# The residual rows of a fused attention and FFN block: summed by accumulating DMAs instead of on GpSimd

### What is the reference?

```python
D, E, I = 1024, 8, 4096                       # x: (4, 4096, 1024) f32, 16 heads
xn  = layernorm(x)                            # eps 1e-5
att = layernorm(relu(attention(xn) @ Wo + bo))
# FFN: each token goes to one expert e = argmax(xn @ Wr.T)
h   = gelu(xn @ W1[e] + b1[e])
y   = h @ Wo2 + bo2 + xn
ffn = (y - mean(y)) * rsqrt(var(y) + 1e-12) * gamma + beta
out = x + att + ffn
```

### What does the change do?

GpSimd does no arithmetic in the FFN epilogue any more. `res_scr` is filled in three steps: x is copied into it early in attention (SyncE's queue), beta is added to it by 16 accumulating DMAs in the fourth pass of attention, and the attention rows are added by 16 accumulating DMAs on GpSimd's queue where SyncE stored them before. VectorE makes x times its reciprocal deviation plus bo2 in one instruction, and adds the negative mean while it evicts `yp`. The output tile has three buffers, and the gather of the x rows of block b+2 is issued before the scatter of block b and waits only for VectorE's use of the old rows.

```diff
@@ -222,10 +222,9 @@
         st_a = ExitStack()
         xe = [sb(st_a, f"xe{j}", D, BF16) for j in range(4)]
         xeT = sb(st_a, "xeT", 7168, BF16)
-        xb = [sb(st_a, f"xb{j}", D, F32) for j in range(2)]
+        xb = [sb(st_a, f"xb{j}", D, F32) for j in range(3)]
         rb = [sb(st_a, f"rb{j}", D, F32) for j in range(2)]
         gas = sb(st_a, "gas", D, F32)
-        bes = sb(st_a, "bes", D, F32)
...
@@ -508,6 +505,11 @@
             sy.wait_ge(s_to, 16)
             sy.dma_start(out=iota, in_=iota_c[:, :]).then_inc(s_io, 16)
+            for t in range(16):
+                sy.wait_ge(s_P, 8 * t + 1)
+                sy.dma_start(out=res_scr[t * 128:(t + 1) * 128, :],
+                             in_=x_h[t * 128:(t + 1) * 128, :]).then_inc(s_rx, 16)
+
             sy.wait_ge(s_dst, 1)
             n = sy.value_load(npi[0:1, 0:1])
...
@@ -525,20 +527,13 @@
                 sy.wait_ge(s_w1c[j], 16 * 32)
             for k in range(4):
                 sy.dma_start(out=w1r[k][:, :], in_=w1bf[k]).then_inc(f_w[k], 16)
-            for tt in range(16):
-                sy.wait_ge(s_oa, tt + 1)
-                grp = 0 if tt < 5 else 1 if tt < 12 else 2
-                sy.dma_start(out=res_scr[tt * 128:(tt + 1) * 128, :], in_=rt[tt][:, :]).then_inc(s_rs[grp], 16)
-                if tt == 8:
-
-                    sy.wait_ge(s_rs[0], 16 * 5)
-                    for k in range(4, 8):
-                        sy.dma_start(out=w1r[k][:, :], in_=w1bf[k]).then_inc(f_w[k], 16)
-                    sy.dma_start(out=bo2s[:, :], in_=bo2_h[:, :]).then_inc(s_gb, 16)
+            sy.wait_ge(s_rs[0], 16 * 5)
+            for k in range(4, 8):
+                sy.dma_start(out=w1r[k][:, :], in_=w1bf[k]).then_inc(f_w[k], 16)
+            sy.dma_start(out=bo2s[:, :], in_=bo2_h[:, :]).then_inc(s_gb, 16)
             sy.wait_ge(s_op, 16)
             sy.dma_start(out=gas[:, :], in_=ga_h[:, :]).then_inc(s_gb, 16)
-            sy.dma_start(out=bes[:, :], in_=be_h[:, :]).then_inc(s_gb, 16)
             for k in range(8, NE * 16):
                 sy.wait_ge(f_Z, 2 * (k - 8) + 2)
...
@@ -558,45 +553,28 @@
                 out=xe[b % 4][:, :], out_offset=None, in_=xn_scr[:, :],
                 in_offset=bass.IndirectOffsetOnAxis(idxg[:, b:b + 1], 0)).then_inc(f_g[b % 4], 16)
-        def gp_gather_rows(ge, b):
+        def gp_gather_x(ge, b):
             if b >= 2:
-                ge.wait_ge(f_b2, b - 1)
-                ge.wait_ge(f_xa, b - 1)
+                ge.wait_ge(f_x, b - 1)
             ge.indirect_dma_start(
                 out=xg[b % 2][:, :], out_offset=None, in_=x_h[0:T, :],
                 in_offset=bass.IndirectOffsetOnAxis(idxg[:, b:b + 1], 0)).then_inc(f_xg[b % 2], 16)
+
+        def gp_gather_res(ge, b):
+            if b >= 2:
+
+                ge.wait_ge(f_o, b - 1)
             ge.indirect_dma_start(
                 out=rb[b % 2][:, :], out_offset=None, in_=res_scr[:, :],
                 in_offset=bass.IndirectOffsetOnAxis(idxg[:, b:b + 1], 0)).then_inc(f_rb[b % 2], 16)
-
-        def gp_beta(ge, b):
-            ge.wait_ge(f_rb[b % 2], 16 * (b // 2 + 1))
-            ge.wait_ge(f_xg[b % 2], 16 * (b // 2 + 1))
-            ge.tensor_tensor(out=rb[b % 2][:, :], in0=rb[b % 2][:, :], in1=xg[b % 2][:, :],
-                             op=ALU.add).then_inc(f_xa, 1)
-            ge.wait_ge(f_xa, b + 1)
-            ge.tensor_tensor(out=rb[b % 2][:, :], in0=rb[b % 2][:, :], in1=bes[:, :],
-                             op=ALU.add).then_inc(f_be, 1)
-
-        def gp_norm(ge, b):
-
-            ge.wait_ge(f_rs, b + 1)
-            if b >= 2:
-
-                ge.wait_ge(f_sc[b % 2], 16 * (b // 2))
-            ge.tensor_scalar(out=xb[b % 2][:, :], in0=xg[b % 2][:, :], scalar1=rsx[b % 2][:, :],
-                             scalar2=nmx[b % 2][:, :], op0=ALU.mult, op1=ALU.add).then_inc(f_nx, 1)
-            ge.wait_ge(f_nx, b + 1)
-            ge.tensor_tensor(out=xb[b % 2][:, :], in0=xb[b % 2][:, :], in1=bo2s[:, :],
-                             op=ALU.add).then_inc(f_b2, 1)
         def gp_scatter(ge, b):
             ge.wait_ge(f_o, b + 1)
             ge.indirect_dma_start(
                 out=y_h[:, :], out_offset=bass.IndirectOffsetOnAxis(idxs[:, b:b + 1], 0),
-                in_=xb[b % 2][:, :], in_offset=None,
-                bounds_check=T - 1, oob_is_err=False).then_inc(f_sc[b % 2], 16)
+                in_=xb[b % 3][:, :], in_offset=None,
+                bounds_check=T - 1, oob_is_err=False).then_inc(f_sc[b % 3], 16)
         def gp_ffn(ge, first):
             nxt = 4
...
@@ -612,20 +590,19 @@
                         ge.wait_ge(s_rs[0], 16 * 5)
                         ge.wait_ge(s_rs[1], 16 * 7)
                         ge.wait_ge(s_rs[2], 16 * 4)
-                        ge.wait_ge(s_gb, 48)
+                        ge.wait_ge(s_gb, 32)
                     for j in range(2):
-                        gp_gather_rows(ge, j)
+                        gp_gather_x(ge, j)
                     for j in range(2):
-                        gp_norm(ge, j)
-                        gp_beta(ge, j)
+                        gp_gather_res(ge, j)
                     while nxt < NBLK and in_order.index(("T", nxt - 4)) < in_order.index(("Y", b)):
                         gp_gather_xe(ge, nxt)
                         nxt += 1
+                if b + 2 < NBLK:
+                    gp_gather_x(ge, b + 2)
                 gp_scatter(ge, b)
                 if b + 2 < NBLK:
-                    gp_gather_rows(ge, b + 2)
-                    gp_beta(ge, b + 2)
-                    gp_norm(ge, b + 2)
+                    gp_gather_res(ge, b + 2)
         @block.gpsimd
         def _(ge):
...
@@ -668,6 +645,11 @@
                 for c in range(18):
                     ge.wait_ge(s_P, 128 * g + 7 * c + 1)
+                    if g == 3 and c < 16:
+                        if c == 0:
+                            ge.wait_ge(s_rx, 16 * 16)
+                        ge.dma_start(out=res_scr[c * 128:(c + 1) * 128, :], in_=be_h[:, :],
+                                     max_dma_last_dim=4096, accum_op=ALU.add).then_inc(s_rbe, 16)
                     i = 18 * g + c
                     if i < 96 and i % 6 == 5:
                         ge.dma_start(out=wo2bf[i // 6], in_=wo2_h[i // 6]).then_inc(s_wo2c, 16)
...
@@ -686,12 +668,18 @@
             ge.wait_ge(s_op, 4)
             for b in range(4):
                 gp_gather_xe(ge, b)
+            ge.wait_ge(s_rbe, 16 * 16)
+            for tt in range(16):
+                ge.wait_ge(s_oa, tt + 1)
+                grp = 0 if tt < 5 else 1 if tt < 12 else 2
+                ge.dma_start(out=res_scr[tt * 128:(tt + 1) * 128, :], in_=rt[tt][:, :],
+                             max_dma_last_dim=4096, accum_op=ALU.add).then_inc(s_rs[grp], 16)
             gp_ffn(ge, True)
             with ge.If(n > 1):
                 with ge.Fori(1, n) as _p:
...
@@ -1254,33 +1242,35 @@
             link(ve.bn_stats(out=bnx[:, 6:12], in_=xg[j][:, 512:1024]))
             link(ve.bn_aggr(out=mvx[:, :], in_=bnx[:, :].rearrange("p (c s) -> p c s", s=6)))
             link(ve.tensor_scalar(out=mvx[:, 1:2], in0=mvx[:, 1:2], scalar1=EPS1, scalar2=None, op0=ALU.add))
-            if b >= 2:
-                ve.wait_ge(f_b2, b - 1)
             ve_rsqrt(ve, link, rsx[j], mvx[:, 1:2])
-            ve.scalar_tensor_tensor(out=nmx[j][:, :], in0=mvx[:, 0:1], scalar=-1.0, in1=rsx[j][:, :],
-                                    op0=ALU.mult, op1=ALU.mult).then_inc(f_rs, 1)
+            link(ve.scalar_tensor_tensor(out=nmx[j][:, :], in0=mvx[:, 0:1], scalar=-1.0, in1=rsx[j][:, :],
+                                         op0=ALU.mult, op1=ALU.mult))
+            if b >= 3:
+
+                ve.wait_ge(f_sc[b % 3], 16 * (b // 3))
+            ve.scalar_tensor_tensor(out=xb[b % 3][:, :], in0=xg[j][:, :], scalar=rsx[j][:, :], in1=bo2s[:, :],
+                                    op0=ALU.mult, op1=ALU.add).then_inc(f_x, 1)
         def ve_ffn(ve, link):
             ve_x(ve, link, 0)
             for b in range(NBLK):
                 j = b % 2
+                row = xb[b % 3]
                 last = b == NBLK - 1
                 if b + 1 < NBLK:
                     ve_x(ve, link, b + 1)
-                ve.wait_ge(f_b2, b + 1)
-                if b >= 2:
-
-                    ve.wait_ge(f_o, b - 1)
+                ve.wait_ge(f_x, b + 1)
                 for h in range(2):
                     lo = h * 512
                     if last or h == 0:
                         ve.wait_ge(f_Y, b + 1 + (h if last else 0))
                         hi = lo + 512 if last else 1024
-                        ins = ve.tensor_tensor(out=xb[j][:, lo:hi], in0=yp[j][:, lo:hi],
-                                               in1=xb[j][:, lo:hi], op=ALU.add)
+                        ins = ve.scalar_tensor_tensor(out=row[:, lo:hi], in0=yp[j][:, lo:hi],
```

(30 more changed lines are left out.)

### Where does the old version spend its time?

One profiled execution on the slowest core, in us unless ns is written; L12 is line 12 of the kernel. 1 busy time (PEld: TensorE's weight loads), 2 busy tenths in 40 slices (PEclk: granted clock), 3 DMA queues, 4 the chain that ended last, 5 costly groups with the idle time before them and its releaser, 6 DMA issues.

```text
span 1840.6 us, 43623 instructions; the slowest of 8 cores (1833.6 to 1840.6 us)
## 1 busy us (share of the span) xinstructions
PE 1667.7 (91%) x15711; PEld 948.7 (52%) x15784; DVE 845.8 (46%) x1554; ACT 1328.7 (72%) x1508; POOL 339.0 (18%) x357
## 2 busy tenths in 40 slices
PE   3779998999999999999999988889799999999992
PEld 3554554554554554554554543334666666666651
DVE  5752453443443444443443443148315455565454
ACT  3659998999999999999999999977533332333210
POOL 3211000000010000000000000001314344444342
PEclk9989999999999999999999999999999999999996
DMA  8735444445554454454444447637855655556411
GB/s 226 211 68 87 82 76 70 71 74 95 91 99 72 82 88 70 70 87 70 70 71 70 71 93 168 153 58 263 291 192 196 218 188 181 193 182 206 161 53 52
DMA packets 49314, 226.24 MB, mean 123 GB/s; under 512 B 7632, under 2 KB 8272, under 8 KB 46800
## 3 DMA queue, kind: packets, MB, share of 16 engines
q0 software_dynamic: 20160, 120.08, 33.8%
q1 hardware_dynamic: 28368, 102.84, 17.3%
q10 hardware_dynamic: 576, 0.45, 0.1%
HBM read 286.25 MB, written 97.52 MB: 209 GB/s over the span
## 4 chain that ended last, share of the span: by engine, by line
PE 83%; issue 6%; DVE 4%; ACT 4%; DMA 2%; DVEq 0%; SPq 0%; POOL 0%; ACTq 0%; POOLq 0%
PE accAB L954 23%; PE sc L943 14%; PE zp L734 14%; PE yp L747 11%; PE fb L836 8%; PE fb L841 5%; PE yp L1040 3%; ACT P L1180 3%; PE fb L851 1%; DMA xt<-xseq 1%; PE fb L794 1%; PE fb L801 1%; PE tp L901 1%; ACT xnf L1145 1%; DMA xg<-xseq,idxg 1%
## 5 line engine op out<-in xcount | busy, mean ns | idle before, releaser
L1180 ACT ACTIVATE P<-sc,tiny 128x1024 bf16<-128x1024 f32 x1024 | 1059.5, 1124 | 29.6 <-PE sc L943 25.7
L954 PE MATMUL accAB<-P,V 64*128 64x512 bf16 x4096 | 626.2, 377 | 10.1 <-DVE stAB L1478 4.7
L943 PE MATMUL sc<-QT,KT 64*128 64x512 bf16 x2048 | 403.9, 378 | 53.9 <-issue 24.4
L734 PE MATMUL zp<-xeT,w1r 128*128 128x288 bf16 x2048 | 289.6, 287 | 9.7 <-ACT hT L1087 9.7
L1087 ACT ACTIVATE hT<-zp,small 128x288 bf16<-128x288 f32 (+2 forms) x256 | 120.1, 470 | 239.1 <-PE zp L734 235.2
L954 PEld LDWEIGHTS accAB<-P,V 64*128 64x128 bf16 x4096 | 224.8, 93 | 113.3 <-issue 38.0
L943 PEld LDWEIGHTS sc<-QT,KT 64*128 64x128 bf16 x2048 | 123.5, 93 | 278.5 <-issue 250.4
L747 PE MATMUL yp<-wo,hT 128*128 128x512 bf16 x1032 | 263.2, 379 | 2.9
L734 PEld LDWEIGHTS zp<-xeT,w1r 128*128 128x128 bf16 x2048 | 200.7, 98 | 103.3 <-issue 10.3
L661 POOL DMA_DIRECT2D w1bf<-w_c x128 | 63.1, 493 | 885.7 <-ACT P L1180 885.7
L836 PE MATMUL fb<-xnT,wqkv 64*128 64x512 bf16 x1344 | 214.5, 377 | 3.3 <-DVE QT L1319 0.6
(11 more groups left out here) (152 smaller groups left out, 1297.9 us busy)
## 6 DMA issues: line engine op xcount, KB each, us to landing
w1bf<-w_c POOLq DMA_DIRECT2D x128, 512.0 KB, 5.5
w1r<-w1bf SPq DMA_DIRECT2D x128, 512.0 KB, 4.5
xt<-xseq SPq DMA_DIRECT2D x32, 512.0 KB, 8.2
wo2bf<-wo_c POOLq DMA_DIRECT2D x16, 512.0 KB, 5.8
wo<-wo2bf SPq DMA_DIRECT2D x16, 512.0 KB, 5.3
res_scr<-rt SPq DMA_DIRECT2D x16, 512.0 KB, 3.3
xn_scr<-xnf POOLq DMA_DIRECT2D x16, 256.0 KB, 8.4
wqkv<-wq_c POOLq DMA_DIRECT2D x8, 256.0 KB, 7.7
```

The source lines that it names most:

```text
L734: ins = te.matmul(zp[z % 2][:, 0:CAP], w1r[k % 8][:, kc * 256 + (ic % 2) * 128:kc * 256 + (ic % 2 + 1) * 128], xeT[:, kc * XR + lo:kc * XR ...
L943: ins = te.matmul(sc[n % 2][:, h * 512:(h + 1) * 512], KT[g % 2][h * 64:(h + 1) * 64, c * 128:(c + 1) * 128], QT[g % 2][h * 64:(h + 1) * 6 ...
L954: return te.matmul(acc[h][:, :], V[(n // 128) % 2][lo:lo + 64, c * 192 + h * 64:c * 192 + h * 64 + 128], P[n % 6][lo:lo + 64, h * 512:(h + ...
L1180: se.activation(out=P[n % 6][:, :], in_=sc[n % 2][:, :], func=AF.Exp, bias=negm[g % 2][:, :], scale=0.125).then_inc(s_P, 1)
```

### What were the times without the change?

| | |
|---|---|
| device time, three runs | 1846.56, 1847.58, 1861.35 us; median 1847.58 us |
| span of the profiled execution | 1840.6 us on the slowest core (1833.6 to 1840.6 over the cores) |
| TensorE (PE) busy | 1667.7 us, 91% |
| ScalarE (ACT) busy | 1328.7 us, 72% |
| VectorE (DVE) busy | 845.8 us, 46% |
| GpSimd (POOL) busy | 339.0 us, 18% |
| chain that ended last | PE 83%, issue 6%, DVE 4%, ACT 4%, DMA 2% |
| stores of the attention rows, 512 KB each, issue to landing | 3.3 us, x16 |

### What happened to the run time?

Slower: a run takes 1.8% more time than it did.

The changed kernel takes 1886.2 us (median of 4, 1883.41 to 1888.86) against 1854.46 us (median of 4, 1846.56 to 1867.18); ratio 1.018, 95% interval 1.0118 to 1.0242. In some executions of either kernel the cores of one die show a lower granted clock and the time is some per cent longer; the ratios leave out those over 1.5% above the kernel's fastest, the medians do not. Beside experiments 1 to 4 the kernel before took 1844.35 us (median of 19), so experiments are compared through their ratios. In the changed kernel's profiled execution the slowest core is core 1 with a span of 1886.7 us (time 1888.27 us); before, core 1 had 1834.1 us.

A forecast was written before the change was run, and what follows sets the result against it. The prediction took TensorE to bound the FFN stage, with a late last eviction to be saved at the end. From 1847.6 us, minus 14.75 at the end, plus 2 at the FFN's head, it forecast 1835 us, range 1828 to 1850.

The forecast's parts named there:

- The gain at the end: At the FFN's end: last half evicted as TensorE ends, scatter moves from 1825.97 to about 1811.2 us, gain 14.75 us.
- The step that failed: Sum over the whole kernel: 1847.6 minus 14.75 at the end plus 2 at the FFN's head gives 1835 us.
- The loss at the head of the FFN: Before the first gelu: accumulated attention rows land in near 5.5 us each, some backlog may build, 2 us of loss.
- the slack of 11.57 us: At the FFN's head: tile 11 applied by 1284.21, gelu table load at 1295.78, so 11.57 us to spare.
- The rival that the prediction named: FFN head: accumulates one by one, 6.7 us each, tile 11 35 us late, 1868 us; chance of over 1% slower 0.12.
- The FFN in between: FFN stage from 1500 on: TensorE busy 99.42 of every 100 us; nothing the change touches can shorten it.

The follow-up runs named there:

- experiments 1 to 4: Changed kernel without beta adds: ratio 1.0051; with attention rows stored plainly: 1.0212; with fills spread out: 1.0006; with plain stores, no x copies or beta adds: 0.9926.

### Why was the prediction wrong?

The forecast was 1835 us, a gain of 12.75 us, with a range of 1828 to 1850; the changed kernel took 1886.2 us. The main cause of the loss: 16 DMAs that copy x and 16 that add beta run while attention runs, closely one after the other, fill the DMA engines (busy for 0.98 of the time in the pass with the beta adds, 0.44 before), and TensorE then stands still for want of its next instructions, which come by DMA too. Attention ended at 1264.5 us instead of 1223.6, 41 us late. With the same DMAs spread over three and four passes it ended at 1228.2 us and the whole kernel took 1843.7 us, the same as before the change (ratio 1.0006, 0.9973 to 1.0039). That the stops are waits for instructions is shown by their places: each of the 6 to 10 long stops of a core stands at the start of a block of 256 instructions and ends about 1 us behind the packet of 16 KB that brings it, and before the change there is none. The packet came late: in the pass with the beta adds it started 8.7 us after TensorE had entered the block before (median), 3.2 us before the change, and a block lasted 9.9 us. What on the DMA engines held it back, long packets or the load as a whole, isn't shown.

Step by step:

- The gain at the end: with GpSimd's sums gone the last block is evicted as soon as its matmuls are over, and the last scatter moves by 14.75 us. Right in its mechanism and nearly in size. The second half of the last block is evicted as soon as its matmuls are over. Core 6 after the change, timeline:

```profile
1839.28 13.98 PE L762 MATMUL yp<-wo,hT 128*128 128x512 bf16 x64
...
1853.36 0.75 DVE L1268 SCALAR_TENSOR_TENSOR xb<-yp,tiny,xb 128x512 f32<-128x512 f32 x1 [4.88 <-PE yp L762]
...
1857.12 1.28 DVE L1290 SCALAR_TENSOR_TENSOR xb<-xb,tiny,rb 128x1024 f32<-128x1024 f32 x1 [0.17 <-DVE tiny L1288]
1859.28 1.00 POOL L574 DMA_INDIRECT y<-xb,idxs  x1 [10.72 <-DVE xb L1290]
```

  From eviction to scatter it is 5.92 us (before 5.86), from the last matmul to the end 17.7 us (before 35.3): 17.6 us gained. The 3 us above the forecast lie behind the last scatter (11.7 us to the end instead of 14.6; with plain stores of the attention rows it was 14.6 again, with the DMAs spread out 13.4), and their cause stays open. With the new epilogue alone, without copies and accumulates, the kernel took 1833.5 us, ratio 0.9926.

- The step that failed: the sum had two terms, the end and the head of the FFN, and none for the 32 DMAs that the change puts into attention; the prediction does not mention them. No instruction of attention waits for them, but they share the DMA engines with the casts and with TensorE's instructions. They cost 41 of the 53 us lost. With the beta adds alone left out, passes 3 and 4 took 271.8 us instead of 298.8, all that they had lost. The Trainium skill says in "DMA: Bandwidth & Descriptors", "Issuing engines are not separate DMA queues", that DMAs issued by the scalar, sync or gpsimd engine run on the same 16 DMA engines and interleave. The trace agrees: beside the x copies, which SyncE issues, a 32 KB packet of the casts, which GpSimd issues, took 4.6 to 4.8 us instead of 3.1 to 3.3.

- The loss at the head of the FFN: the attention rows are accumulated now, an accumulate was put near a cast's 5.5 us, and 2 us of loss were taken. Mis-sized: the accumulates landed in 13.4 us in the median and the head lost 12.4. That of tile 11, for which the first gelu waits, took 16.1 to 19.8 us over the cores (18.7 on core 1), so the slack of 11.57 us that the prediction had read was used up. A 4 KB packet of these accumulates took 351 to 376 ns, one of the plain stores and loads of SyncE's queue before 170 to 179 ns (means of the cores, from the first issue to the last landing of the rows; medians 328 and 159). The Trainium skill has in "Collectives: The Full Stack", "The bandwidth ceiling: the fold count and why AG ≠ RS ≠ AR", that the add of a ReduceScatter needs two source reads and that it so reaches half the rate of the copying AllGather. The medians here agree with a factor of two for an accumulate from SBUF; why it is so no run here shows. With 16 accumulates in 47 us beside the weight loads the engines are full (share 1.02). Core 1 after the change, timeline: the accumulate of tile 11, the gelu that waited for it, and TensorE behind the gelu.

```profile
1336.23 0.85 POOL L675 DMA_DIRECT2D res_scr<-rt  x1 [4.16 <-ACT rt L1174]
...
1355.01 1.28 ACT L1075 ACT_TABLE_LOAD   x1 [7.74 <-DMA res_scr<-rt]
1356.95 13.49 PE L722 MATMUL zp<-xeT,w1r 128*128 128x288 bf16 x88 [15.99 <-ACT hT L1075]
```

  TensorE stood for 15.99 us where it had stood for 8.26 us on the same core, and the next 88 matmuls took 13.49 us, where they had taken 12.47: the granted clock was 0.80 from 1357 to 1370, 0.86 in the 13 us that answer to them before. A further wait for a gelu, 2.74 us at 1376.42, follows; the rest of the 12.4 us isn't taken apart. With plain stores put back the head took 105.2 us instead of 116.3 (103.9 before).

- The rival that the prediction named, accumulates of the rows one after the other, tile 11 35 us late, 1868 us: the direction came out, its place and size did not. Tile 11 held the gelu up by 7.7 us, not 35, while the beta adds, where nobody waits for them, cost 27. Its 1868 us, 18 us short of the measured time, owes nothing to the main cause.

- The FFN in between is bound by TensorE and the change can't shorten it. Right: 473.3 us from its first to its last output matmul, before and after.

Together, in medians of the cores: 41 us lost in attention, 12.4 at the head, 17.6 won at the end: 35 us more of span, against 12.75 us of gain forecast.

### What carries over to other kernels?

A transfer that nobody waits for is not free: before work is moved into DMAs, look at the DMA share of the stage that it moves into, with an accumulate counted at one and a half to two times a copy's packet time, and spread the transfers so that the share stays far from 1 (in attention 0.57 cost little here, 0.82 to 0.98 cost 8 to 27 us). The share alone doesn't decide, though. At the head of the FFN before the change, on core 1, it was 0.99 and TensorE never stopped:

```profile
1304.00:1320.00 16.00, 16.00 (x140) 12.91 (x138) 9.07 (x29) 9.78 (x18) 8.19 (x4) 1.00 0.99 325
```

A block of 256 instructions lasts 13 to 18 us there, 9.9 in attention, and the packets beside it are of 4 KB and not of 32 KB; which of the two spares TensorE isn't shown. When a busy TensorE stops inside a run of like instructions and the profile names "issue", look at the instruction queue's packets. And price each part of a change in the stage where it runs: here one part won 17.6 us and two others lost 53.

### What did the runs show of the hardware?

- TensorE's instructions come by DMA in blocks of 16 KB, 256 records each, about 100 in attention on each core, and they are held up when data fills the DMA engines. With the share at 0.98 in the pass with the beta adds TensorE stood for up to 8.6 us for one (10.1 with the rows stored plainly); with the share at 0.44 never over 1.5 us. With the share at 0.99 in the FFN, with 4 KB packets and blocks that last 13 to 18 us, it did not stop either.
- Blocks are brought late, one ahead: in pass 3 the packet of a block started 3.2 us after TensorE had entered the one before it, 8.7 us once the beta adds ran beside it (medians of 96 blocks; a block lasts 9.9 us).
- A 4 KB packet took 170 to 179 ns as a plain store or load around the output projection, 351 to 376 ns as an accumulate from SBUF there, 393 to 463 ns as a copy from DRAM to DRAM beside the casts, and 611 to 702 ns as an accumulate from DRAM there; with the accumulates spread, 406 to 469 ns (passes 3 and 4, means of the cores). The 32 KB packets of the casts, beside the dense x copies, took 4.6 to 4.8 us instead of 3.1 to 3.3 (from 140 to 290 us).
- A stop of 6.94 us also costs afterwards: in the 10 us behind it the granted clock was 0.75 in the mean (levels 1.2 and 2.4 GHz), and of 33.4 us lost on core 1 in two passes 8.2 were neither that stop nor another for instructions.
